# Two layer normalisations of a two-layer network: the normalising step moved from VectorE to ScalarE, with a scale and an offset per row

### What is the reference?

```python
def _layernorm(x, g, b, eps=1e-05):
    mu = jnp.mean(x, axis=-1, keepdims=True)
    var = jnp.mean(jnp.square(x - mu), axis=-1, keepdims=True)
    return (x - mu) * jax.lax.rsqrt(var + eps) * g + b

# the gate branch of layer 1, on xn = layernorm(x)
x1 = xn + _layernorm(_attention(xn, ...), ln1_g, ln1_b)       # small attention, 16 heads
h  = x1 + _layernorm(_moe(x1, gate_w, ...), ln2_g, ln2_b)     # 8 experts, top 2
# the result: s is a causal attention over xn
out = x + s * silu(h)
```

### Which lines change?

The class `Norm` gets two steps instead of `finish`. `factors` leaves on VectorE, per row, only the scale (the reciprocal, where GpSimd has not made it) and a new offset, minus mean times scale, as one 128x16 instruction. `apply` does the normalising on ScalarE, 16 activations of 128x128 per chunk with a scale and an offset per row. VectorE now makes the factors of chunk c + 1 before the gain of chunk c, and so waits there for the root of chunk c + 1. On ScalarE the normalising stands ahead of the copies (routing) or of Silu (join) of the chunk before.

```diff
+    def factors(self, link, c):
+        q = slice(c * CT, (c + 1) * CT)
+        link.eng.wait_ge(self.rstd_ready, c + 1)
+        if not self.powers:
+            link(self.nc.vector.reciprocal(self.rstd[:, q], self.std[:, q]))
+        self.nc.vector.scalar_tensor_tensor(self.offset[:, q], self.stats[:, q, 0], -1.0, self.rstd[:, q], ALU.mult, ALU.mult)\
+            .then_inc(self.factors_ready, 1)
+
+    def apply(self, act, c, src, out, sem):
+        act.wait_ge(self.factors_ready, c + 1)
+        for i in range(CT):
+            n = c * CT + i
+            last = self.nc.scalar.activation(out[:, i, :], src[:, i, :], ACT.Identity, bias=self.offset[:, n:n + 1],
+                                             scale=self.rstd[:, n:n + 1])
+        last.then_inc(sem, 1)
...
@@ layer1_route, scalar
+                part = lambda c: s[:, c * CT:(c + 1) * CT, :]
                 norm.root(act, 0, t["eps"][:])
+                norm.apply(act, 0, part(0), part(0), normed)
                 for c in range(CHUNKS):
                     if c + 1 < CHUNKS:
                         norm.root(act, c + 1, t["eps"][:])
+                        norm.apply(act, c + 1, part(c + 1), part(c + 1), normed)
                     for q in range(4 * c, 4 * c + 4):
@@ layer1_route, vector
                 norm.begin(link, 0, s[:, 0:CT, :])
+                norm.factors(link, 0)
                 for c in range(CHUNKS):
                     q = slice(c * CT, (c + 1) * CT)
                     if c + 1 < CHUNKS:
                         norm.begin(link, c + 1, s[:, (c + 1) * CT:(c + 2) * CT, :])
-                    norm.finish(link, c, s[:, q, :], s[:, q, :], normed)
+                        norm.factors(link, c + 1)
                     dve.wait_ge(normed, c + 1)
@@ layer1_join, scalar
                 part = lambda c: y[0][:, c * CT:(c + 1) * CT, :]
+                norm.apply(act, 0, part(0), part(0), normed)
                 for c in range(CHUNKS):
+                    if c + 1 < CHUNKS:
+                        norm.apply(act, c + 1, part(c + 1), part(c + 1), normed)
                     act.wait_ge(inner, c + 1)
                     nc.scalar.activation(part(c), part(c), ACT.Silu).then_inc(gated, 1)
@@ layer1_join, vector
                 mix(0)
+                norm.factors(link, 0)
                 for c in range(CHUNKS):
                     if c + 1 < CHUNKS:
                         mix(c + 1)
-                    norm.finish(link, c, part(y[0], c), part(y[0], c), normed)
+                        norm.factors(link, c + 1)
                     dve.wait_ge(normed, c + 1)
```

More of the change, by code:

```diff
@@ L125, in __init__ @@
         self.stats_ready, self.rstd_ready = sem(name + "_stats_ready"), sem(name + "_rstd_ready")
+        self.factors_ready, self.offset = sem(name + "_factors_ready"), sb(name + "_offset", [P, TILES], F32)
         if powers:
```

### What does the profiler show before the change?

The page is one execution under the profiler, slowest core; times in us unless marked ns, Lnnn a source line. Parts: engine busy times, 40 slices in busy tenths (PEclk is TensorE's granted clock), DMA queues, the critical chain, the costliest instruction groups (busy, mean ns, idle before and its releaser), DMA issues. The chain is left out here.

```text
span 2672.4 us, 60749 instructions
## 1 busy us (share of the span) xinstructions
PE 2189.7 (82%) x19580; PEld 1687.8 (63%) x19580; DVE 1798.7 (67%) x4504; ACT 1244.1 (47%) x3751; POOL 1090.8 (41%) x1306
## 2 busy tenths in 40 slices
PE   3879522999999993469999999999999998899800
PEld 3479521455555552358888888888888886888800
DVE  6557473677777775677777777777777774555558
ACT  1124320466666662135555555555555554555510
POOL 1736522122222212146666666433333332555534
PEclk9989755699999997689999999999999998999955
DMA  6257544355555531110000000000000002676673
GB/s 134 69 169 245 171 140 41 38 57 56 55 56 55 55 35 59 47 36 22 20 20 20 20 19 20 10 4 4 4 4 4 4 1 86 206 209 207 208 218 106
DMA packets 176134, 196.03 MB, mean 73 GB/s; under 512 B 18096, under 2 KB 140080, under 8 KB 175664
## 3 DMA queue, kind: packets, MB, share of 16 engines
q1 hardware_dynamic: 162736, 167.48, 28.4%
q0 software_dynamic: 13312, 27.49, 2.9%
HBM read 120.46 MB, written 50.63 MB: 64 GB/s over the span
## 5 line engine op out<-in xcount | busy, mean ns | idle before, releaser
L1684 POOL TENSOR_TENSOR a_prob<-a_prob,a_rec 128x256 f32<-128x256 f32 (+1 forms) x512 | 411.7, 822 | 514.5 <-DVE a_rec L1792 514.5
L1719 ACT ACTIVATE a_prob<-a_ps_s,a_nmax 128x128 f32<-128x128 f32 (+1 forms) x1024 | 416.7, 423 | 230.3 <-DVE a_nmax L1780 230.3
L1187 DVE TENSOR_REDUCE f_nmax<-f_ps_s 128x2 f32<-128x512 f32 x512 | 338.7, 688 | 131.4 <-PE f_ps_s L1261 127.4
L1113 ACT ACTIVATE f_prob<-f_ps_t 128x512 f32<-128x512 f32 x512 | 299.7, 602 | 205.1 <-PE f_ps_t L1270 199.7
L1859 PE MATMUL a_ps_s<-a_kT,a_qT 64*128 64x128 f32 (+1 forms) x2048 | 279.9, 371 | 0.0
L1780 DVE TENSOR_REDUCE a_nmax<-a_ps_s 128x2 f32<-128x256 f32 (+1 forms) x512 | 259.9, 549 | 3.1 <-PE a_ps_s L1865 2.0
L653 POOL DMA_INDIRECT scratch_outs<-y,places x224 | 222.9, 995 | 85.9 <-issue 82.6
L1261 PE MATMUL f_ps_s<-f_ks,f_qs 65*128 65x256 bf16 x1024 | 208.4, 287 | 29.4 <-DVE f_nmax L1187 17.8
L1876 PE MATMUL a_ps_t<-ident,a_prob 128*128 128x128 f32 x1536 | 221.1, 280 | 3.4 <-ACT a_probT L1728 2.0
L1270 PE MATMUL f_ps_t<-f_qs,f_ks 68*128 68x256 bf16 x1024 | 203.0, 281 | 23.0 <-DMA f_qs<-f_mT 17.7
L783 PE MATMUL ps_y<-w,hid 128*128 128x128 f32 x1792 | 218.0, 275 | 0.0
(11 more groups left out here) (240 smaller groups left out, 4925.5 us busy)
## 6 DMA issues: line engine op xcount, KB each, us to landing
w<-in_w SPq DMA_DIRECT2D x112, 578.0 KB, 3.8
xr<-scratch_rows SPq DMA_DIRECT2D x112, 130.0 KB, 2.2
f_qs<-f_parts SPq DMA_DIRECT2D x192, 64.0 KB
f_ks<-f_parts SPq DMA_DIRECT2D x192, 64.0 KB
scratch_xnT<-xnT_b SPq DMA_DIRECT2D x16, 256.0 KB, 2.1
scratch_x_rows<-x SPq DMA_DIRECT2D x4, 1024.0 KB, 5.5
f_slab<-scratch_xnT SPq DMA_DIRECT2D x32, 128.0 KB, 2.1
scratch_x_rows<-row SPq DMA_DIRECT2D x4, 1024.0 KB, 5.1
```

Source lines behind the costliest of these rows:

```text
L1113: nc.scalar.activation(prob[g % 2][:, k, :], ps_t[h % 2][:], ACT.Exp).then_inc(exp_done, 1)
L1187: nc.vector.tensor_reduce(nmax[j % 2][:, :, h], ps_s[h % 2][:].rearrange("p (r k) -> p r k", r=2), AX_X, ALU.max, negate=True).then_inc(ma ...
L1684: last = nc.gpsimd.tensor_tensor(cols, cols, over(rec[p % 2][:, q, :], (q + 1) * P, 2), ALU.mult)
L1719: last = nc.scalar.activation(prob[p % 4][:, h, cols], ps_s[p % 2][:, h, cols], ACT.Exp, bias=nmax[p % 2][:, q, h:h + 1], accum_out=sums[p ...
```

### How long did it take before?

| what | value |
|---|---|
| time, median of 3 (lowest, highest) | 2667.41 us (2665.56, 2727.72) |
| profiled execution, own time | 2674.15 us |
| span of the profile | 2672.4 us |
| granted clock of TensorE, mean | 0.911 |
| busy: PE, DVE, ACT, POOL | 2189.7, 1798.7, 1244.1, 1090.8 us |
| routing of layer 1: VectorE from its first statistics to the last logits | 1033.65 to 1112.90 us of the span |
| last join: VectorE from its first sum to the last one | 2566.17 to 2665.28 us of the span |
| statistics of a chunk on VectorE (routing) | 3.19 us and 1.17 us |
| gain, addition or gate of a chunk, 128x2048, on VectorE | 2.29 us |
| reciprocal root of a chunk on GpSimd, 128x16 | 2.91 to 3.03 us |
| bias addition or last sum of a chunk on GpSimd, 128x2048, alone | 4.50 us |
| Silu of a chunk on ScalarE, 128x2048 | 1.91 us |

### What was predicted before the run?

Both changed stages were taken to run at VectorE's pace, chunk by chunk, with the rest, over 2,400 us, unchanged. About 12 us off in the routing and 6 us on in the last join gave 2661.5 us, range 2654 to 2668.

### Did it help?

The kernel now needs 0.64% less time.

The kernel with the change takes 2659.3 us (median; 2649.95 to 2706.89), beside 2677.35 us (2665.56 to 2727.72) for the kernel before in the same comparison. The ratio is 0.9936, 95% interval 0.9912 to 0.996: faster by about 17 us, with 11 to 24 us inside the interval. The kernel before had a median of 2667.41 us in its first three executions and 2677.35 us in all twenty, so the ratio says more here than the two medians. The ratio leaves out executions that took over 1.5% more than the fastest of the same kernel, four of the twenty after and two of the twenty before.

What follows compares the result with a forecast made beforehand.

Steps and rivals of the forecast that it cites:

- Both signs: Routing of layer 1 about 12 us shorter; last join 6 us longer.
- the net: Whole kernel: 12 us off and 6 us on, so 2661.5 us, 0.2% faster.
- The routing's term: Routing of layer 1: normalising leaves VectorE, chunks gain 3.3, 1.3, 3.5 and 4.4 us, about 12 us off.
- The small second one: Routing, second chunk: gains only 1.3 us, as its factors wait for a root that ScalarE issues behind four copies.
- The first: Routing, first chunk: its gain still meets GpSimd's additions, 3.3 us off.
- ScalarE's price: Routing: 368 ns or less per 128x128 instruction, at most 5.9 us per chunk, finished while VectorE takes statistics.
- The join's term: Last join: VectorE waits for GpSimd's root; 36 us work, 8 idle, 5 lost from 2622, against 43.3 before: 6 longer.
- GpSimd's line ahead of the fourth chunk's offset: Last join, fourth chunk: last sum, addition and root take about 12 us with one collision, keeping VectorE idle another 8 us.

### Why was the prediction right, and by which terms?

The prediction said 2661.5 us, 0.2% faster, from two terms: about 12 us off in the routing of layer 1, about 6 us on in the last join. The kernel measured 2659.3 us, a ratio of 0.9936 (0.9912 to 0.996) to the kernel before. Both signs were right; the net was too small: the two stages together lost 11.2 us in the traces, by 14.09 less 2.94. That the time itself came within 2.2 us of the forecast is luck. It was counted from 2667.41 us, the median of three executions, and the median of twenty was 2677.35 us: a start 10 us too low and a net that was too small made up for each other.

**Main cause.** The gain is the routing. There VectorE works chunk after chunk and everything behind waits for it. Its 16 normalising instructions per chunk, 4.19 us undisturbed and 11.38 us for the first chunk, went to ScalarE, where they end while VectorE takes statistics, multiplies by the gain and adds. The stage shrank from 118.14 to 104.05 us; VectorE completed the fourth chunk 57.30 us after its first statistics instead of 69.83 us, and 57.25 and 57.62 us after them in two other traced kernels with the same routing. With the change in the routing alone the kernel measured 0.9938 (0.9905 to 0.997), as much as with all of it.

**The routing's term, about 12 us, held up to the fourth chunk.** Forecast were gains of 3.3, 1.3, 3.5 and 4.4 us; the trace shows 3.74, 1.47, 3.49 and 3.83 us, 12.53 us together. The small second one was foreseen rightly: the third chunk's factors, which VectorE makes ahead of the second chunk's gain, wait 2.56 us for a root that ScalarE issues behind four copies. The first came out by another collision than the one counted. It was to be the gain that meets GpSimd's additions; the gain ran undisturbed in 2.28 us, and the offsets ahead of it met them, 3.30 and 1.43 us instead of 0.18. The size agrees because either way the gain runs only once the additions have ended. What was not foreseen are 1.56 us in the logits after the last chunk. TensorE had a granted clock of 1.00 in that tail where the kernel before had 0.82, and did the same 64 matmuls and transposes in 7.40 instead of 8.95 us. This part is not a steady gain: with the change in the routing alone the traced tail had 0.82 and took 9.05 us, and the routing 106.1 us.

**ScalarE's price was a wrong bound that did no visible harm.** The prediction had at most 368 ns for one 128x128 instruction, 5.9 us a chunk, from an exponential that reads PSUM. The new instruction reads SBUF and has scale and offset per row: 481 ns each in the mean, 6.27 us for the 16, overlapped. The first normalising did hold up the second chunk's root, for which VectorE waited 2.23 us, but the offset behind that wait was held by GpSimd's last addition in any case. ScalarE is thus slower at this than VectorE, and it pays only where the time is hidden. With the same normalising on ScalarE but in the chunk's own turn, VectorE waited 30.8 us for it, the routing took 131.0 us and the kernel measured 1.0037 (1.0009 to 1.0065). So it is the chunk of lead that makes the move pay; fewer instructions on VectorE alone do not.

**The join's term, 6 us longer, had the right mechanism and was counted too large.** VectorE was to stand idle about 20 us for the root of the third chunk, which GpSimd makes only after a bias addition that waits for a load, and 8 us for that of the fourth; the trace shows 21.02 and 7.58 us. VectorE was to lose 5 us to GpSimd; the addition of the fourth chunk took 6.47 instead of 2.29 us beside GpSimd's last sum. The join took 109.17 us instead of 106.23 us: 2.94 us longer. The overestimate has two parts. From the third chunk's root to VectorE's last sum the kernel took 47.6 us where 49 were counted: 35.9 of work, 7.6 idle and 4.2 lost, for 36, 8 and 5. And that root came 54.5 us after the join's first sum instead of 55.8 us, since the load was there 1.3 us sooner. This second part is no effect of the change: in two other traced kernels whose join was not changed the root came at 54.8 and 55.0 us. Their joins took 105.2 and 105.4 us, and that of a third, with the change, 109.7 us, so the change costs 2.9 to 4.5 us there. One price inside the sum was wrong without showing: GpSimd's line ahead of the fourth chunk's offset (a last sum, the bias addition and the root with its preparation) was put at about 12 us with one collision, and took 14.0 us (6.42, 4.50, 0.22 and 2.91). With the change in the join alone the kernel measured 1.0038 (1.0003 to 1.0073), with 37.7 us of waiting for the root in all.

**The line in front of the root is the cause in the join.** With GpSimd making the root ahead of the wait for the load, the idle time before the third chunk's offset fell from 21.02 to 3.38 us, the join from 109.2 to 102.8 us, and the whole kernel measured 0.9919 (0.9893 to 0.9945), which by itself is not apart from the 0.9936 of the change. The join lost less than the idle time, for there was a new collision: the offset, 128x16 and 0.17 us alone, took 4.46 us where GpSimd had begun its bias addition just before it.

**What stays open.** The stages that changed account for 14.09 less 2.94, so 11.2 us; the ratio's middle is 17 us and its interval ends at 11 us. The remaining 6 us are not shown to come from the change. The time up to the routing, same instructions in all, ran from 1023.8 to 1077.4 us over the six traced kernels, and TensorE's mean granted clock in it from 0.90 to 0.84. Over thirty executions of the kernel before, 0.001 of mean clock goes with 1.9 us; the executions in the ratio had a mean of 0.914 after the change, and those thirty one of 0.910. Put on the same clock the kernel is some 10 to 12 us shorter with the change (an estimate from these executions), which is what the stages give. Why the clock was higher in these executions, and in the tail of the routing in some, no run shows.

### What carries over to other kernels?

Moving work to an engine that is slower at it can pay if the waiting engine gets the result a chunk ahead; the same move without the lead costs time. Before moving, follow what the freed engine will wait for next: in the routing it was ready work, in the join a small root queued on a third engine behind a load it does not need, and that load itself queued behind others. And look at a tiny new instruction for what may run beside it, since its price is set by that and not by its size.

### What did the runs show of the hardware?

- In these traces a VectorE instruction with two tensor inputs in SBUF is held until a GpSimd addition of 128x2048 that had begun earlier has ended: the 128x16 offset took 4.46 us beside one and 0.17 us alone, the 128x2048 addition 6.47 us instead of 2.29 us. The 16 normalising instructions, one tensor and two operands per row, were held up as well: 12.55 us beside two such additions, 4.19 us alone. Statistics (3.18 us) and a 128x16 reciprocal (0.25 us) next to such additions were not. The Trainium skill, "SBUF — State Buffer", section "SBUF: two separate sides", says of the ports that the two engines share that the "shared pair is an **exclusive lock**, not a bandwidth split", taken by VectorE also for an operation with two SBUF inputs, against a GpSimd operation that reads SBUF. These traces agree for the offset and the addition, with the numbers just given.
- GpSimd waits in its turn: its last sum, 4.50 us alone, took 6.41 us where VectorE's gain of 2.29 us had begun just before it.
- ScalarE takes 6.27 us for 16 instructions of 128x128 from SBUF with scale and offset per row, so about 0.39 us from one to the next (6.27 us by 16), where one lasts 481 ns; VectorE took 4.19 us for the same 16.
- TensorE's granted clock in a tail of 64 short instructions was 1.00 (2.4 GHz throughout) in the kernel after and 0.82 (part of it at 1.2 GHz) in the kernel before. Ahead of it TensorE had been busy for 7.66 of 9.60 us and for 6.99 of 13.40 us. Its busy time in the tail was 7.40 and 8.95 us. With the change in the routing alone the same tail had 0.82 and 9.05 us, after 6.91 of 8.80 us. Over the whole last join, where TensorE has no work, the clock was 0.50 (1.2 GHz).
